# Attention and a routed feed-forward layer: ScalarE's order in the expert loop, the place of the token weights and sums, and one transpose

### What is the reference?

```python
xn = layernorm(x)                                      # x: (4, 1024, 128), float32
Q, K, V = xn @ wq + bq, xn @ wk + bk, xn @ wv + bv
scores = where(col <= row + 1, -1e9, Q @ K.T / sqrt(128))
attn = softmax(scores) @ V @ wo + bo
t = rmsnorm(xn) * norm_scale
vals, idx = top_k(t @ gate_w.T + gate_b, 4)            # of 32 experts
combine = zeros(T, 32).at[rows, idx].add(softmax(vals))
h = swiglu(einsum('th,efh->tef', t, w1) + b1)          # w1: (32, 256, 128)
ffn = einsum('tef,ehf->th', h * combine[:, :, None], w2) + combine @ b2
out = xn + attn + (xn + ffn)                           # in the kernel: one sum in xs
```

### What was edited?

ScalarE's step was S, X, E, W and becomes S, W, X, E; the waits that W carries once are moved with it. The twelve large VectorE operations and four small ones that pick each token's four weights move from batch 0 of attention to steps 50 to 65 of the expert loop, one in each step. The 32 weighted sums, which stood in batches 1 to 3 of attention, are spread over batches 0 to 3, one in each of 32 places. The transposes of the expert weights change from a matmul by the identity to `transpose`.

```diff
-                        last = pe.matmul(big[0:E + 1, g, 512 + P * j:512 + P * j + P], comb[:, BT * c + 4 * g + j, :],
-                                         ident[:], start=True, stop=True)
+                        last = pe.transpose(big[0:E + 1, g, 512 + P * j:512 + P * j + P], comb[:, BT * c + 4 * g + j, :],
+                                            ident[:])
...
                 if is_pair(n + HW_AHEAD):
                     tile_S(n + HW_AHEAD)
+                if n == -W_AHEAD:
+                    act.wait_ge(planned, PLAN)
+                    act.wait_ge(addressed, addresses_made(BATCHES - 1, 1))
+                if is_pair(n + W_AHEAD):
+                    tile_W(n + W_AHEAD)
                 if is_pair(n + T_AHEAD):
                     tile_X(n + T_AHEAD)
                 if is_pair(n):
                     tile_E(n)
-                if n == -W_AHEAD:
-                    act.wait_ge(planned, PLAN)
-                    act.wait_ge(addressed, addresses_made(BATCHES - 1, 1))
-                if is_pair(n + W_AHEAD):
-                    tile_W(n + W_AHEAD)
...
                 elif n == 46:
                     last_tiles()
+                elif 50 <= n < 50 + 4 * BATCHES:
+                    pick_weights((n - 50) // 4, (n - 50) % 4)
...
-            def beside(c, m):
-                if c == 0:
-                    pick_weights(m // 2, m % 2)
-                else:
-                    n = 8 * (c - 1) + m
-                    sums(n * len(FETCHES) // 24, (n + 1) * len(FETCHES) // 24)
...
-                beside(c, 0)
+                sums(8 * c + 0, 8 * c + 0 + 1)
...
-                beside(c, 7)
+                sums(8 * c + 7, 8 * c + 7 + 1)
```

More of the change, by code:

```diff
@@ L908, in _ @@
                     tile_S(n + HW_AHEAD)
[L909 to L912, removed]
                 if n == -W_AHEAD:
@@ L918, in _ @@
                     tile_W(n + W_AHEAD)
+                if is_pair(n + T_AHEAD):
+                    tile_X(n + T_AHEAD)
+                if is_pair(n):
+                    tile_E(n)
                 if n >= 0 and n % NP in (1, 3) and n + NP < PAIRS:
@@ L1241, in pick_weights @@
                        .then_inc(picking, 1)
+                elif m == 1:
                     dve.wait_ge(picking, 4 * b + 1)
@@ L1244, in pick_weights @@
                        .then_inc(picking, 1)
-                else:
+                elif m == 2:
                     dve.wait_ge(picking, 4 * b + 2)
                     dve.tensor_reduce(wk[:, rows, :], picked[:], AX.X, ALU.add).then_inc(picking, 1)
+                else:
                     dve.wait_ge(picking, 4 * b + 3)
@@ L1365, in _ @@
                 aside(n)
-            def beside(c, m):
-                if c == 0:
-                    pick_weights(m // 2, m % 2)
-                else:
-                    n = 8 * (c - 1) + m
-                    sums(n * len(FETCHES) // 24, (n + 1) * len(FETCHES) // 24)
             def attend(c, r):
                 row_max(c, 2)
-                beside(c, 0)
+                sums(8 * c + 0, 8 * c + 0 + 1)
                 row_max(c, 3)
                 add_attention(c, 0)
-                beside(c, 1)
+                sums(8 * c + 1, 8 * c + 1 + 1)
                 row_max(c, 4)
                 add_attention(c, 1)
-                beside(c, 2)
+                sums(8 * c + 2, 8 * c + 2 + 1)
                 row_max(c, 5)
                 add_attention(c, 2)
-                beside(c, 3)
+                sums(8 * c + 3, 8 * c + 3 + 1)
                 row_max(c, 6)
                 add_attention(c, 3)
-                beside(c, 4)
+                sums(8 * c + 4, 8 * c + 4 + 1)
                 row_max(c, 7)
@@ L1393, in attend @@
                 add_bias(c, 1)
-                beside(c, 5)
+                sums(8 * c + 5, 8 * c + 5 + 1)
                 add_attention(c, 4)
                 add_attention(c, 5)
-                beside(c, 6)
+                sums(8 * c + 6, 8 * c + 6 + 1)
                 add_attention(c, 6)
```

### Where does the old version spend its time?

One profiled execution on the slowest core, in us unless ns is written; L12 is line 12 of the kernel. 1 busy time (PEld: TensorE's weight loads), 2 busy tenths in 40 slices (PEclk: granted clock), 3 DMA queues, 4 the chain that ended last, 5 costly groups with the idle time before them and its releaser, 6 DMA issues. The chain is left out here.

```text
span 483.4 us, 9076 instructions
## 1 busy us (share of the span) xinstructions
PE 333.2 (69%) x2213; PEld 277.5 (57%) x2213; DVE 283.9 (59%) x1064; ACT 253.4 (52%) x657; POOL 252.7 (52%) x283
## 2 busy tenths in 40 slices
PE   3648636766655666657665566659989998999963
PEld 2537515655555555546555555544865875875852
DVE  5885684356666655535655544451586575686574
ACT  1676347355666655574566665555534543544430
POOL 3067777777777776000277077771000477777700
PEclk9565757599999999985999999998999999999995
DMA  6999974445444444321345344341000112111430
GB/s 183 424 401 406 357 200 142 126 121 158 135 145 141 140 146 137 88 77 56 99 140 145 103 134 131 100 109 38 1 1 0 28 50 56 51 55 53 117 99 22
DMA packets 72356, 61.83 MB, mean 128 GB/s; under 512 B 9169, under 2 KB 62834, under 8 KB 72050
## 3 DMA queue, kind: packets, MB, share of 16 engines
q1 hardware_dynamic: 61810, 43.42, 27.9%
q0 software_dynamic: 8192, 16.79, 11.7%
q10 hardware_dynamic: 2304, 1.05, 0.8%
HBM read 27.61 MB, written 33.62 MB: 127 GB/s over the span
## 5 line engine op out<-in xcount | busy, mean ns | idle before, releaser
L697 PE MATMUL big<-prob,probT 128*128 128x128 f32 x640 | 96.8, 297 | 93.7 <-issue 77.8
L441 POOL DMA_INDIRECT slots<-tt,pos x128 | 125.8, 983 | 60.1 <-issue 37.2
L697 PEld LDWEIGHTS big<-prob,probT 128*128 128x128 f32 x640 | 83.1, 203 | 107.8 <-issue 96.4
L460 POOL DMA_INDIRECT tt<-ys,back x64 | 61.4, 959 | 126.4 <-issue 113.8
L1329 DVE TENSOR_SCALAR prob<-big,b_s 128x128 f32<-128x128 f32 x160 | 55.4, 346 | 112.0 <-PE big L697 112.0
L875 ACT ACTIVATE prob<-big,bias_s 128x256 f32<-128x256 f32 x80 | 37.9, 475 | 96.4 <-PE big L687 96.3
L460 POOL DMA_INDIRECT fetched_s<-ys,back x64 | 61.1, 955 | 19.5 <-issue 18.6
L893 ACT COPY probT<-w_s 128x256 f32 x160 | 57.0, 407 | 0.0
L1331 DVE TENSOR_SCALAR prob<-big,b_s 128x128 f32<-128x128 f32 x160 | 54.7, 342 | 0.1
L706 PE MATMUL mid<-w_s,probT 128*128 x320 | 51.4, 286 | 1.4 <-DVE probT L1339 1.4
L706 PEld LDWEIGHTS mid<-w_s,probT 128*128 128x128 f32 x320 | 44.6, 202 | 1.6 <-issue 1.6
(11 more groups left out here) (198 smaller groups left out, 469.0 us busy)
## 6 DMA issues: line engine op xcount, KB each, us to landing
ys<-fetched_s SPq DMA_DIRECT2D x4, 2560.0 KB, 24.5
xg<-slots SPq DMA_DIRECT2D x160, 64.0 KB
ys<-ye SPq DMA_DIRECT2D x40, 256.0 KB
w_s<-w SPq DMA_DIRECT2D x1, 4096.0 KB
xs<-x SPq DMA_DIRECT2D x4, 512.0 KB, 4.8
w_s<-w SPq DMA_DIRECT2D x1, 2048.0 KB
slots<-tt,pos POOLq DMA_INDIRECT x128, 4.6
out<-xs SPq DMA_DIRECT2D x8, 256.0 KB, 2.5
```

The costliest lines, as they stand in the source:

```text
L441: pool.indirect_dma_start(slots, bass.IndirectOffsetOnAxis(pos[:, n:n + 1], 0), tt[:, n // K, :], None).then_inc(scattered[h], 16)
L460: pool.indirect_dma_start(fetched_row(4 * i + j), None, ys, bass.IndirectOffsetOnAxis(back[:, n:n + 1], 0))\
L697: last = pe.matmul(big[:, n % 2, at:at + P], wx[:, n % 2, i, P * w:P * w + P], xgT[:, n % 2, P * i:P * i + P], start=True, stop=True)
```

### How fast was the old version?

| | |
|---|---|
| median of 3 executions | 487.82 us (484.46 to 488.65) |
| profiled execution | 485.17 us, span 483.4 us |
| busy: TensorE, VectorE, ScalarE, GpSimd | 333.2, 283.9, 253.4, 252.7 us |
| expert loop, first to last X of ScalarE (line 875) | 77.7 to 317.4 us |
| granted TensorE clock, mean of the span | 0.898 |

### What did the forecast say?

The prediction took the expert loop to be bound by a ring of waits, not a full engine. The loop would end about 42 us earlier and attention gain 5 us: 488 - 42 - 5, about 441 us, range 424 to 462.

### What happened to the run time?

Faster: a run takes 13.3% less time than it did.

The changed kernel takes 422.87 us (median of 4 runs, 420.48 to 424.15) against 488.0 us: ratio 0.8672, 95% interval 0.8616 to 0.8729. The forecast was 441 us, 424 to 462: the direction was right, and the gain larger than the range allowed, by 1.1 us, less than the spread of the runs.

What follows compares the result with a forecast made beforehand.

Steps and rivals of the forecast that it cites:

- A ring of waits: Expert loop: ScalarE waits 1.17 us for T in a 2.91 us step; W's 0.71 us moves into that idle time.
- The free step: Expert loop: X, E, S and W come to about 1.9 to 2.0 us, so some 2.05 us where nothing else holds.
- the last 31 steps: Expert loop behind pair 48: about 0.85 us gained each, 26 us, less 6 us for the picks.
- The scatter's limit: Expert loop until 190.8 us: scatter supplies a pair per 2.56 us; pair 48 near 205 us, 22 us gained.
- The picks in the loop: Expert loop: picks of 1.22 us each fill VectorE past 2.05 us in twelve steps, costing 6 us.
- Attention: Attention, mostly full of TensorE: 5 us gained from moved picks, spread sums and cheaper transposes.
- 11 us of sums in batch 0: Attention, batch 0: loses 15 us of VectorE's picks and gets 11 us of sums.
- 22 + 20 + 0 + 5 = 47: Whole kernel: 22 us to pair 48, 26 less 6 us for the other 31 pairs, 5 us in attention.
- The way to a slower end: Expert loop: SyncE, held by the scatter, holds back stores and lets TensorE's clock fall; about 495 us, chance 0.02 for slower.

### Why was the prediction right in direction and too small?

**Main cause.** ScalarE ran its two copies of a pair's w1 at the end of a step, behind work that waited for TensorE, and TensorE's next step could not start before them. A ring of waits set the step at 2.91 us, with no engine full. With the copies ahead of that wait they fall into time in which ScalarE idled, and a step that nothing else holds (a free step) takes 1.71 to 1.75 us, with ScalarE full and TensorE nearly so. With the copies moved and nothing else changed, the kernel took 425.27 us against 487.59; with the rest of the change kept and the copies put back, it took 478.18 us, against 422.87 for the whole change. The forecast had this cause.

**The free step: mis-sized, and this is the step of the forecast that failed.** The forecast took "some 2.05 us" for a free step; it is 1.73 us in the mean. It added ScalarE's four pieces of work, 0.42 + 0.70 + 0.47 + 0.37 = 1.96 us in the changed kernel, and some latency. But records of one engine overlap: the copies start 0.31 us after a record of 0.42 us began, the next activation 0.60 us after a pair of copies of 0.70 us began. By starts, that step is 1.71 us. The trace of before already had this size: ScalarE's step of 2.91 us held a single wait, of 1.17 us, which leaves 1.74 us of its own work. For the last 31 steps, those behind pair 48, the first pair that was forecast to need the last of the scatter, the forecast gained 26 us before the picks; with the copies moved alone these steps took 58.6 us instead of 90.7, 32.1 us less. This is the largest part of the miss.

**The scatter's limit: right.** The forecast said that the faster loop would run into GpSimd's scatter and that pair 48 would come near 205 us, after 227; it came at 203.1. SyncE waited 36.2 us for the scatter, and since its program stores results behind the loads, ScalarE waited 25.4 us for stores. With the pairs loaded from the input x and no such wait (which leaves the routing of rows out), the time falls from 422.87 to 398.48 us; the same loads leave the old order at 486.68 us, against 487.59. So the limit appeared with the faster loop and keeps 24.4 us of what the copies' move could give.

**The picks in the loop: right in size, but with little gain.** The picks, VectorE's work that selects each token's four weights, were put at 6 us of loop. In the same 31 steps they cost 65.3 - 58.6 = 6.7 us (whole change less copies' move alone), as VectorE is full in such a step. In attention their going helps. Together, moving picks and spreading sums is not a gain that these runs can show once the copies are early: the whole change but for the cheaper transposes took 427.56 us (425.14 to 428.31, on a chip where the kernel before took 486.08), the copies' move alone 425.27 us (424.47 to 426.75). With the copies late the picks cost the loop nothing, because its ring left VectorE idle for 1.45 us in each step; what is moved into idle time is free only as long as the idle time lasts.

**Attention: too small.** The forecast had 5 us for it all; in the traces the four batches shorten by 7.8 us and the end behind them by 1.2, together 9.0. With the old transposes put back the kernel took 4.7 us more by the medians, and its batches 4.1 us more: TensorE's time counts here, and the records of its transposes went from 64 to 32. The Trainium skill, "Perfetto Trace Analysis", section "Transposes", asks that logical transposes use transpose and not a standard matmul; the trace agrees, 1.94 to 1.04 us for eight. The other 4.9 us are what is left for picks and sums; no run parts them fully. With the sums kept in the last three batches the kernel took 424.66 us, 1.8 us more, a difference within the spread of the runs (1.2 us in the traces). The forecast's 11 us of sums in batch 0 equals 32 records of 0.35 us, again a sum of durations; at 1.14 us for four, the eight sums take about 9.1 us.

**What was left out.** The work between ScalarE's last activation of the loop and attention, the end of the last pairs, also shortens: 14.2 to 10.5 us, 3.7 us that no term held. The sum in the traces: 23.6 (to pair 48) + 25.4 (31 steps) + 3.7 + 7.8 + 1.2 (attention and its end) = 61.7 us, where the forecast had 22 + 20 + 0 + 5 = 47. The medians differ by 65.1 us: the traced execution of before was 2.8 us below its median and that of the changed kernel 1.3 us above.

**The way to a slower end** was that SyncE's waits hold the stores and lower TensorE's clock. Both happened, as the 25.4 us and a granted clock of 0.56 behind the longest gap, 8.68 us without work for TensorE, show. Together with the waits for the scatter they cost 24.4 us, by the run without them, less than half of the 62.3 us that the copies' move gave in spite of them. The share of the clock alone was not measured.

### What carries over to other kernels?

When no engine is full in a steady loop, follow what each step's first instruction started right behind; if that is work on an in-order engine that needs nothing of this step, put it ahead of the instruction that waits. Take an engine's own time for a step from the starts of its records, as the step less the engine's waits in it (2.91 - 1.17 = 1.74 us here), not from the sum of their durations. Then ask which supply the faster loop will meet next, and let the queue that waits for it hold nothing else.

### What did the runs show of the hardware?

- Records on one engine overlap: ScalarE's records of a step sum to 1.96 us, and the step takes 1.71 us.
- TensorE's granted clock falls in gaps and stays low for a while after work has resumed. In the kernel before, two stretches of the loop (start and end; length; busy us and count for PE, PEld, DVE, ACT, POOL; granted clock; DMA share; GB/s):

```profile
217.00:226.00 9.00, 6.77 (x30) 6.24 (x30) 3.46 (x12) 3.54 (x10) 0.00 (x0) 0.50 0.21 61
```
```profile
230.00:317.00 87.00, 53.44 (x419) 48.60 (x419) 45.48 (x155) 52.33 (x150) 51.86 (x55) 1.00 0.44 121
```

  Steps took 4.44 us at 0.50 (1.2 GHz), behind a gap of 3.74 us in TensorE's work in which ScalarE computed two exponentials, against 2.91 at 1.00 (2.4 GHz). In the changed kernel the two steps behind TensorE's longest gap, 8.68 us, took 2.70 and 2.49 us at a mean of 0.56, against 1.72 at 1.00 soon after. The Trainium skill, "TensorE: Matmul & The Clock Gate", section "HAM oscillation — how this bites in real kernels", tells of the same pattern, waits for data between bursts of matmuls that leave each burst to begin at the slow clock; the trace agrees.
- A float32 transpose of a 128 x 33 block left half the records of a float32 matmul by the identity (32 against 64), each of 273 ns in the median, and took about half the time.
